# Latent attention: the clip of the scores moved ahead of the exponential, which then works in place

**Profiler page.** One profiled execution on the slowest core, in us unless ns is written; L12 is line 12 of the kernel. 1 busy time (PEld: TensorE's weight loads), 2 busy tenths in 40 slices (PEclk: granted clock), 3 DMA queues, 4 the chain that ended last, 5 costly groups with the idle time before them and its releaser, 6 DMA issues.

```text
span 1342.3 us, 51133 instructions
## 1 busy us (share of the span) xinstructions
PE 1214.7 (90%) x19272; PEld 821.7 (61%) x19272; DVE 1163.6 (87%) x2999; ACT 982.1 (73%) x1912; POOL 809.1 (60%) x1258
## 2 busy tenths in 40 slices
PE   6898988987899999999999999998899998999998
PEld 3666666655677777777777777777455544444443
DVE  5999999987899999998888888886488788999998
ACT  4888888875788888888888888887444445666665
POOL 7888898882366666664444434445434335777776
PEclk9999999998999999999999999998999998999999
DMA  7200000000000000000000000000000000000000
GB/s 180 65 3 2 3 3 3 3 3 2 3 3 3 3 2 3 2 3 14 18 14 18 14 18 14 16 11 3 1 1 0 0 0 9 21 20 19 21 20 22
DMA packets 26107, 18.92 MB, mean 14 GB/s; under 512 B 3904, under 2 KB 23344, under 8 KB 25904
## 3 DMA queue, kind: packets, MB, share of 16 engines
q1 hardware_dynamic: 25024, 15.83, 4.3%
q10 hardware_dynamic: 880, 0.17, 0.1%
HBM read 11.80 MB, written 4.19 MB: 12 GB/s over the span
## 4 chain that ended last, share of the span: by engine, by line
PE 41%; POOL 26%; issue 16%; DVE 10%; ACT 5%; POOLq 1%; DVEq 1%; DMA 0%; ACTq 0%; SPq 0%
PE SS L1199 4%; PE PB L1205 4%; PE B L1008 4%; PE B L1199 4%; PE SS L986 4%; PE SS L1205 4%; POOL rstd L467 3%; DVE negm L747 3%; POOL Y L457 3%; POOL veps L465 3%; PE PB L582 2%; ACT QKT L735 2%; POOL xn L470 2%; PE B L563 2%; POOL r L892 2%
## 5 line engine op out<-in xcount | busy, mean ns | idle before, releaser
L747 DVE TENSOR_REDUCE negm<-SS 128x8 bf16<-128x1024 f32 (+1 forms) x256 | 302.2, 1181 | 37.1 <-PE SS L520 35.3
L884 POOL TENSOR_TENSOR r<-r,mvc 128x256 f32<-128x256 f32 x64 | 39.3, 614 | 217.4 <-DVE mvc L832 217.4
L528 PE MATMUL SS<-mT,sel 32*128 32x128 bf16 (+1 forms) x2048 | 151.4, 223 | 0.2
L532 PE MATMUL SS<-QKT 32*128 32x128 f16 (+1 forms) x2048 | 144.2, 216 | 0.3 <-issue 0.3
L520 PE MATMUL SS<-QKT 32*128 32x128 f16 (+1 forms) x2048 | 100.7, 214 | 18.2 <-DVE negm L747 10.5
L1240 POOL TENSOR_TENSOR P<-P 128x512 f32<-128x512 f32 x64 | 81.1, 1268 | 50.5 <-ACT P L1225 50.5
L532 PEld LDWEIGHTS SS<-QKT 32*128 32x128 f16 (+1 forms) x2048 | 110.6, 112 | 0.6 <-issue 0.5
L528 PEld LDWEIGHTS SS<-mT,sel 32*128 32x128 bf16 (+1 forms) x2048 | 106.8, 111 | 1.7 <-issue 1.1
L520 PEld LDWEIGHTS SS<-QKT 32*128 32x128 f16 x2048 | 71.7, 92 | 45.9 <-DVE negm L747 30.9
L1225 ACT ACTIVATE P<-B,gate 128x128 f32<-128x128 f32 x256 | 69.7, 385 | 34.7 <-PE B L1199 34.7
L1225 ACT ACTIVATE P<-SS,gate 128x128 f32<-128x128 f32 x256 | 69.6, 382 | 23.2 <-PE SS L1199 22.8
(11 more groups left out here) (218 smaller groups left out, 3850.7 us busy)
## 6 DMA issues: line engine op xcount, KB each, us to landing
out_dram<-O SPq DMA_DIRECT2D x64, 64.0 KB, 1.5
cx<-in_ctx SPq DMA_DIRECT2D x32, 120.0 KB, 2.2
mask_rows<-in_mask_Bx1xS2x_bk SPq DMA_DIRECT2D x1, 960.0 KB, 12.7
X<-in_x SPq DMA_DIRECT2D x2, 256.0 KB, 3.2
w_f<-in_L_xattn_ffW SPq DMA_DIRECT2D x2, 256.0 KB, 3.2
gb<-in_L_xattn_g SPq DMA_DIRECT2D x3, 64.0 KB, 4.8
gb<-in_L_xattn_b SPq DMA_DIRECT2D x3, 64.0 KB, 5.3
id<-in_c_ident SPq DMA_DIRECT2D x1, 64.0 KB, 2.0
```

Of the source, the lines that this page charges most:

```text
L528: pe.matmul(SS[0:nkt, 2 + j % 2, h, :], sel[r, NG * bt + h, 0:nkt], mT[r, :], start=True, stop=False)
L532: mm = pe.matmul(SS[0:nkt, 2 + j % 2, h, :], QKT[r, p, bt, 1, h, 0:nkt], QKT[r, p, bt, 0, h, :], start=False, stop=True)
L747: v.tensor_reduce(negm[:, 2 * u:2 * u + 2, NG * b:NG * b + NG], SS[:, 0:2, :, 0:nk], AX, ALU.max, negate=True).then_inc(pa["max"].sem, 1)
```

**Old kernel.**

- runs: 1345.94 to 1346.78 us, median 1346.57 (3 runs)
- profiled execution: 1344.5 us, span of its instructions 1342.3 us
- mean granted TensorE clock: 0.986
- busy over the span: PE 1214.7 (90%), DVE 1163.6 (87%), ACT 982.1 (73%), POOL 809.1 (60%)
- busy from 150 to 200 us (latent attention), of 50 us: PE 44.83, DVE 47.48, ACT 41.30, POOL 44.24
- busy from 300 to 350 us (seam to the next stage), of 50 us: PE 35.85, DVE 38.60, ACT 29.09, POOL 13.49

**Task.**

```python
scores = jnp.einsum('bhqd,bhkd->bhqk', Q, K)          # 16 heads, d = 8 + 4 rotary
scores = jnp.clip(scores, -80.0, 80.0)
causal = jnp.tril(jnp.ones((S, S), dtype=bool))
scores = jnp.where(causal, scores, -jnp.inf)
weights = jax.nn.softmax(scores / jnp.sqrt(jnp.float32(d_qk)), axis=-1)
attn = jnp.einsum('bhqk,bhkd->bhqd', weights, V)
```

**Patch.** The order of clip and exponential is turned round. VectorE's clip reads the scores from SS in PSUM, bounds them to -80 from below and to `causal` from above, and writes PP in SBUF; `causal` now holds 80 where a key may be seen and -2 to the 60th elsewhere, which two added VectorE operations make from the loaded constant ahead of the first rotary product. ScalarE's exponential then reads and writes PP in place. SS is free for the next scores after the clips instead of the exponentials; the values wait for the exponentials instead of the clips.

```diff
@@ pe_mla: scores(b), values(b)
-                pe.wait_ge(m["exp"].sem, m["exp"].at(4 * s + 2 * b))
+                pe.wait_ge(m["clip"].sem, m["clip"].at(4 * s + 2 * b))
...
-                pe.wait_ge(m["clip"].sem, m["clip"].at(4 * s + 2 * b + 2))
+                pe.wait_ge(m["exp"].sem, m["exp"].at(4 * s + 2 * b + 2))
@@ act_mla: exps
-            def exps(b):
-                s = soft
-                act.wait_ge(m["ST"].sem, m["ST"].at(2 * s + b + 1))
-                act.wait_ge(m["PV"].sem, m["PV"].at(2 * s - 2))
+            def exps(s, b):
                 for u in range(2):
-                    act.activation(PP[s % 2][:, b, 2 * u:2 * u + 2].rearrange("k j g q -> k (j g q)"),
-                                   SS[:, 2 * u:2 * u + 2].rearrange("k j g q -> k (j g q)"),
-                                   ACT.Exp, scale=SCALE_MLA).then_inc(m["exp"].sem, 1)
+                    act.wait_ge(m["clip"].sem, m["clip"].at(4 * s + 2 * b + u + 1))
+                    z = PP[s % 2][:, b, 2 * u:2 * u + 2].rearrange("k j g q -> k (j g q)")
+                    act.activation(z, z, ACT.Exp, scale=SCALE_MLA).then_inc(m["exp"].sem, 1)
@@ dve_mla: clip
-                v.wait_ge(m["exp"].sem, m["exp"].at(4 * s + i + 1))
-                z = PP[s % 2][:, i // 2, i % 2 * 2:i % 2 * 2 + 2].rearrange("k j g q -> k (j g) q")
-                v.scalar_tensor_tensor(z, z, P_LO, causal[:].unsqueeze(1).broadcast_to([128, 2 * NG, 128]),
+                b, u = i // 2, i % 2
+                v.wait_ge(m["ST"].sem, m["ST"].at(2 * s + b + 1))
+                v.wait_ge(m["PV"].sem, m["PV"].at(2 * s - 2))
+                v.scalar_tensor_tensor(PP[s % 2][:, b, 2 * u:2 * u + 2].rearrange("k j g q -> k (j g) q"),
+                                       SS[:, 2 * u:2 * u + 2].rearrange("k j g q -> k (j g) q"), -CLIP,
+                                       causal[:].unsqueeze(1).broadcast_to([128, 2 * NG, 128]),
                                        ALU.max, ALU.min).then_inc(m["clip"].sem, 1)
@@ vector block, ahead of the loop
+            v.tensor_scalar(causal[:], causal[:], -MASKED, MASKED, ALU.mult, ALU.add).then_inc(s_init, 1)
+            v.wait_ge(s_init, 2)
+            v.tensor_scalar(causal[:], causal[:], CLIP, None, ALU.min).then_inc(s_init, 1)
```

More of the change, by code:

```diff
@@ L236, in values @@
                 mm.then_inc(m["PV"].sem, 1)
-            if soft is not None:
-                scores(0)
             if outp is not None and part != 1:
@@ L252, in pe_mla @@
                     mm.then_inc(m["xo_ps"].sem, 1)
+            if soft is not None:
+                scores(0)
             if vals is not None:
@@ L271, in pe_mla @@
                 mm.then_inc(m["xo_ps"].sem, 1)
+            if vals is not None:
+                values(1)
             if soft is not None:
@@ L289, in pe_mla @@
                 mm.then_inc(m["wo"].sem, 1)
-            if vals is not None:
-                values(1)
             if proj is not None:
@@ L336, in act_mla @@
                 ins.then_inc(m["v"].sem, 1)
-            if soft is not None:
-                exps(0)
             if vals is not None:
+                exps(vals, 1)
                 take(0)
[L341 to L346, removed]
             if proj is not None or outp is not None:
@@ L355, in act_mla @@
                 s = split
+                act.wait_ge(m["qB_ps"].sem, m["qB_ps"].at(s + 1))
+                act.wait_ge(m["ST"].sem, m["ST"].at(2 * s - 2))
+                act.activation(mQKT[:, s % 2, 1, 0:2].rearrange("r t g k -> r (t g k)"),
+                               B1.rearrange("r t g k -> r (t g k)"), ACT.Copy).then_inc(m["qB"].sem, 1)
+            if vals is not None:
+                take(1)
+            if split is not None:
+                s = split
                 act.wait_ge(m["k2_ps"].sem, m["k2_ps"].at(s + 1))
@@ L359, in act_mla @@
             if soft is not None:
-                exps(1)
-            if vals is not None:
-                take(1)
+                exps(soft, 0)
         def dve_mla(v, g, norm, proj, split, soft, vals, outp, part=None):
@@ L383, in dve_mla @@
                 v.tensor_tensor(y2[:, :, :, 1], xp[:, :, :, 0], sinw[:, 1], ALU.mult).then_inc(m["t1"].sem, 1)
[L384 to L391, removed]
             if outp is not None and part != 1:
@@ L404, in dve_mla @@
                 s = norm
-                v.wait_ge(m["stats"].sem, m["stats"].at(s + 1))
-                v.wait_ge(m["xn"].sem, m["xn"].at(s))
+                if 2 * s in XB:
+                    v.wait_ge(s_x[XB.index(2 * s)], 16)
+                v.wait_ge(m["aggr"].sem, m["aggr"].at(s))
                 for b in range(2):
-                    ins = v.bn_aggr(mv[:, b, :], st6[:, b, :])
-                ins.then_inc(m["aggr"].sem, 1)
+                    ins = v.bn_stats(st6[:, b, :], X[:, 2 * s + b, :])
+                ins.then_inc(m["stats"].sem, 1)
             if split is not None:
@@ L415, in dve_mla @@
                                 qk[:, :, :, 0:DH], ALU.subtract).then_inc(m["lo"].sem, 1)
-            if vals is not None:
-                clip(vals, 2)
+            if soft is not None:
+                clip(soft, 0)
+            if norm is not None:
+                s = norm
+                v.wait_ge(m["stats"].sem, m["stats"].at(s + 1))
+                v.wait_ge(m["xn"].sem, m["xn"].at(s))
+                for b in range(2):
+                    ins = v.bn_aggr(mv[:, b, :], st6[:, b, :])
+                ins.then_inc(m["aggr"].sem, 1)
+            if soft is not None:
+                clip(soft, 1)
             if split is not None:
@@ L423, in dve_mla @@
                               B0h.rearrange("r t g k -> r (t g k)")).then_inc(m["qA"].sem, 1)
-            if vals is not None:
-                clip(vals, 3)
             if soft is not None:
-                clip(soft, 0)
-                clip(soft, 1)
+                clip(soft, 2)
+                clip(soft, 3)
             if outp is not None and part != 0:
@@ L1391, in _ @@
             latent_attention(pe, pe_mla, -1, 0)
-            pe.wait_ge(s_init, 2)
+            pe.wait_ge(s_init, 4)
             latent_attention(pe, pe_mla, 0, NP - 2)
@@ L1407, in _ @@
             pair_steps(pe, pe_pair, -2, -1, None, ("norm",))
-            pe.wait_ge(mla["exp"].sem, mla["exp"].at(4 * NP))
+            pe.wait_ge(mla["clip"].sem, mla["clip"].at(4 * NP))
             pair_steps(pe, pe_pair, -1, 0, 0)
```

2 lines of the change are left out of this document (1 added, 1 removed).

**Estimate beforehand.** VectorE and PE, handing a ring back and forth, were taken to bound the 9.22 us step; 28 x 0.71 = 19.9 less 0.9 gave 19.0 us saved, so 1327.6, with 8 in 10 between 1319 and 1341.

**Effect.** Faster: a run takes 1.6% less time than it did.

| | before | after |
|---|---|---|
| median of the runs, us | 1346.26 (1345.49 to 1346.78, 4 runs) | 1324.96 (1324.17 to 1325.87, 4 runs) |
| ratio, 95% interval | | 0.9842 [0.983, 0.9854] |
| profiled execution, its span, us | 1344.5, 1342.3 | 1325.87, 1324.0 |
| mean granted TensorE clock | 0.986 | 0.980 |

A forecast was written before the change was run, and what follows sets the result against it.

The forecast's parts named there:

- Clip from PSUM: VectorE's 128 clips reading scores from PSUM: no more exclusion with GpSimd, 1.14 us start to start, 1.22 to the end.
- upper bounds of 1.46 and 1.628: Clip spacing if GpSimd exclusion stays (1345.6 us, chance 0.10); longest clip row, used for the slow clip (1351, chance 0.06).
- Exponential in place: ScalarE's 128 exponentials reading SBUF instead of PSUM: e = 0.05 us more each, bounded by nothing and 0.25.
- ScalarE's ring: First copy to first copy, through exponentials, values(1), scores(1) and key transposes: 8.13 + 4e, so 8.33 us a step.
- the rival that it decides: ScalarE's ring sets the step: 8.73 us and 1334 with e = 0.15, 8.93 and 1339 with 0.2; chance 0.16.
- The ring: Projection, rotation, GpSimd, query transposes at 2.75, then PE's rows and 0.04 to VectorE's start: a step of 8.51 us.
- The covers: Three waits beside the 8.51 us step all hold, by 0.02 to 0.12, and each costs at once when its cover is gone.
- (a): scores(1) waits for two VectorE clips: ready at 4.97 against 4.99; ring 6.21 + 2s, 8.49 us at s = 1.14.
- Number of steps: Latent attention steps 1 to 28 each gain 0.71 us: 28 x 0.71 = 19.9.
- Step 0: First latent step: new waits lengthen it from 7.19 to about 8.1 us, so 0.9 lost.
- Seam: Passage to the next stage: set at nothing; 1.9 us lost without PE's idle cover, or as much gained.
- PE alone bounds: Rival: GpSimd, no longer interrupted, delivers 0.2 us sooner; step 8.28, 1321 us; chance 0.08.

The follow-up runs named there:

- The start: Changed kernel plus 24 and 32 extra unread TensorE transposes in steps -1 and 0: 1325.98 us, against 1324.99 for the changed kernel.
- The seam's run: Changed kernel with ScalarE's last exponentials ahead of the projection copies and VectorE's O and two clips ahead of two subtractions: 1323.93 us, ratio 0.9833.
- the clip alone: Changed kernel with TensorE's old order, statistics ahead of O, take(1) last on ScalarE; PSUM clip and in-place exponential kept: 1356.02 us, ratio 1.0082.
- the head alone: Kernel before with OT and xn transposes ahead of scores(0), statistics behind O, aggregate behind the first clip: 1367.13 us, ratio 1.0158.

**Why the prediction was nearly right, point by point.**

- **Clip from PSUM.** 1.14 from start to start was taken, 1.13 measured, and the exclusion went (run with the clip from SBUF). The upper bounds of 1.46 and 1.628 fell. The Trainium skill's figures (VectorE: DVE Perf Modes, "The TRN2 errata"), an estimate of 0.065 more, are not borne out here: median 1.215 from PSUM against 1.217 from SBUF.
- **Exponential in place.** e = 0.05 was taken. The two start 1.90 ahead of the next row (63.54 to 65.44) for 1.81, so 0.045 each. ScalarE's ring was summed to 8.33 and is 8.24 at most, the step once PE's gap is filled, so the rival that it decides fell, by 0.10 a step or more.
- **The ring.** The query transposes were put at 2.75 behind the rotary multiply, and stand at 67.53 - 64.76 = 2.77, released by L451. That this was the new late point is right. From there 5.76 was summed and 5.57 measured: the failed terms are the output projection, 0.64 for a measured 0.50, and the projection's first half, 0.86 for 0.78 (scores 0.60 for 0.55; the end took 0.10 more). The 0.64 was read behind a wait of 0.24; without one the row takes 0.50. That is the 0.17 between 8.51 and 8.34.
- **The covers.** (a), the ring through two clips, was summed to 8.49 against 8.51, a cover of 0.02; it is 8.24 against 8.34, a cover of 0.10. That "every one of them costs at once" is wrong by that much for the clips: of the added 1.13 the step took 1.03.
- **Number of steps.** 28 steps at 0.71 were counted; 29 at 0.896 came, 6.1 us more than the sum; the last of them alone gave 1.58 (9.89 to 8.31).
- **Step 0** was to lose 0.9 by waits, and loses 1.05 where the clock stays at 1.00 (*The start*): that part was right. But the way to step 1 lost 1.75 and 3.79 in the two profiles; slower rows were not in the sum.
- **Seam.** "I set it at nothing": it lost 1.99, and a longer stretch there was the prediction's own sign of being wrong. The size is near the 1.9 named for exponentials without cover, but by luck: values(0) came no later than before, and scores(1) did, behind the moved values(1) at a low clock. The seam's run gave the time back. The stages behind were to start earlier by as much and no more; they lost 1.90 at a lower granted clock.

*PE alone bounds* was the rival nearest to the time, 1321, but not its mechanism: PE still waits for L451.

So a larger gain in the steps and larger losses at both ends, -6.1 against +2.9, +2.0 and +1.9, nearly cancel. That they do is luck: the end time was hit more closely than its terms.

**What to carry to other kernels.**

An operand's memory can matter more than an operation's length: look for rows of another engine that take two lengths, and see whose queue they hold up. A change of such a kind and the order around it are one thing: the clip alone cost 11 us, the head alone 21, all parts together gained 21. Look a few rows behind the place of a loss for its cause: at the seam the wait named beforehand held its cover, and a row moved elsewhere in the step came late. Price a row by its distance to the next one in a stretch without waits, and price the first and last steps on their own, with the clock that they get.

**What the hardware showed unexpectedly.**

TensorE's granted clock fell to 0.50 in step 0 behind one idle time of 2.02 us, while before had 1.88 there and kept 1.00; extra work on PE in steps -1 and 0 moved the fall to about 35 us, behind a stop of 2.83 (3.18 in the other such run that was traced) whose cause stays open.
